# First attention of a two-layer block: the value matmuls in blocks of eight key tiles in place of four

## The edit

The ring of exponentials has eight slots in place of four. Two quads are issued back to back after every fourth unit, in place of one after every second; the last two of a head fall into unit 1 of the next head, as one did before. The number of matmuls, exponentials and reductions is the same. ScalarE's wait for a free slot (it names `PSLOTS`) moves with the ring.

```diff
-PSLOTS = 4
+PSLOTS = 8
+VQ = 2
...
                 for place, (kind, dh, k) in enumerate(PLAN[u]):
-                    if place == len(PLAN[u]) // 2 and u % 2 == 1 and not (first and e == 0 and u < 2):
-                        yield ("values", u // 2 - 1)
+                    if place == len(PLAN[u]) // 2 and u % (2 * VQ) == 1 and not (first and e == 0 and u < 2 * VQ):
+                        for q in range(VQ):
+                            yield ("values", u // 2 - VQ + q)
...
             if last and e == NB - 1:
-                yield ("values", UNITS // 2 - 1)
+                for q in range(VQ):
+                    yield ("values", UNITS // 2 - VQ + q)
```

## The program it belongs to

```python
q = _rope(proj(Wq, bq))
k = _rope(proj(Wk, bk))
v = proj(Wv, bv)
scores = jnp.einsum('bhtd,bhsd->bhts', q, k) / scale
attn = jax.nn.softmax(scores, axis=-1)
out = jnp.einsum('bhts,bhsd->bhtd', attn, v)
```

## Baseline

| what | value |
|---|---|
| time, median of 3 runs | 7284.79 us (7281.6 to 7296.04) |
| the profiled execution's own time, its span | 7305.15 us, 7303.3 us |
| 300 to 1000 us: TensorE, VectorE, ScalarE busy, granted clock | 622.84, 535.11, 398.35 us; 0.86 |
| 1000 to 2000 us, the same | 947.99, 772.47, 622.29 us; 0.87 |
| 2000 to 3000 us, the same | 946.54, 782.10, 630.79 us; 0.89 |
| instructions of value matmuls in the first attention | 8192, 8 to a quad, so 1024 quads |
| of them from 1000 to 3000 us | 4780 |
| reductions of chunks by VectorE | 4096, mean 684 ns |

### Its profile

One profiled execution on the slowest core, in us unless ns is written; L12 is line 12 of the kernel. 1 busy time (PEld: TensorE's weight loads), 2 busy tenths in 40 slices (PEclk: granted clock), 3 DMA queues, 4 the chain that ended last, 5 costly groups with the idle time before them and its releaser, 6 DMA issues. The chain is left out here.

```text
span 7303.3 us, 103748 instructions
## 1 busy us (share of the span) xinstructions
PE 6518.1 (89%) x31272; PEld 3233.2 (44%) x31272; DVE 5018.0 (69%) x8970; ACT 3233.6 (44%) x3980; POOL 1854.8 (25%) x1290
## 2 busy tenths in 40 slices
PE   8699999999999999999999817689999999999898
PEld 4334444444444444444445315445554554555454
DVE  5488777777778778887832674366667767766765
ACT  2156666666666566666641203223333333333333
POOL 5300000000000000000001116535555555555555
PEclk8789888988889798998975857799999999999999
DMA  5411111111111111111012604433323323322321
GB/s 211 151 42 37 37 37 32 41 33 38 37 32 42 32 37 37 39 36 35 28 38 80 163 23 89 105 89 83 81 66 92 95 66 89 98 66 75 104 74 38
DMA packets 303481, 480.13 MB, mean 66 GB/s; under 512 B 99362, under 2 KB 177764, under 8 KB 284036
## 3 DMA queue, kind: packets, MB, share of 16 engines
q1 hardware_dynamic: 288516, 454.66, 21.4%
q0 software_dynamic: 14464, 18.97, 1.5%
HBM read 260.60 MB, written 109.08 MB: 51 GB/s over the span
## 5 line engine op out<-in xcount | busy, mean ns | idle before, releaser
L491 DVE TENSOR_REDUCE b_mx<-b_pm 128x1 f32<-128x512 f32 x4096 | 2555.4, 684 | 612.9 <-PE b_pm L423 612.0
L467 ACT ACTIVATE b_e<-b_ps 128x1024 f32<-128x1024 f32 x2048 | 1998.0, 1022 | 1276.3 <-PE b_ps L413 1257.7
L423 PE MATMUL b_pm<-b_k,b_q 48*128 48x512 f32 x4096 | 1637.3, 492 | 127.8 <-DMA b_v<-scratch_vs 60.1
L423 PEld LDWEIGHTS b_pm<-b_k,b_q 48*128 48x128 f32 x4096 | 753.9, 206 | 1575.1 <-DVE b_mx L491 1331.1
L413 PE MATMUL b_ps<-b_q,b_k 50*128 50x512 f32 x4096 | 1342.9, 465 | 39.0 <-issue 29.2
L441 PE MATMUL b_po<-b_e,b_v 128*32 128x512 f32 x8192 | 1240.1, 681 | 0.9 <-ACT b_e L467 0.6
L1627 ACT ACTIVATE d_e<-d_ps 128x1024 f32<-128x1024 f32 (+1 forms) x640 | 600.8, 939 | 1308.8 <-PE d_ps L1581 747.6
L1688 DVE TENSOR_REDUCE d_mx<-d_pm 128x1 f32<-128x512 f32 (+3 forms) x1280 | 736.4, 603 | 358.3 <-PE d_pm L1561 218.8
L1511 POOL TENSOR_TENSOR d_esum<-d_esum,d_e 128x1024 f32<-128x1024 f32 (+1 forms) x384 | 807.7, 2103 | 548.6 <-ACT d_e L1627 542.1
L597 POOL MEMSET c_ones<- 1x128 f32 x1 | 0.2, 194 | 3451.2 <-POOLq L235 3451.2
L413 PEld LDWEIGHTS b_ps<-b_q,b_k 50*128 50x128 f32 x4096 | 683.1, 208 | 85.6 <-issue 38.0
(11 more groups left out here) (171 smaller groups left out, 6687.1 us busy)
## 6 DMA issues: line engine op xcount, KB each, us to landing
d_xc<-scratch_x1t SPq DMA_DIRECT2D x128, 512.0 KB, 4.8
b_q<-scratch_qs SPq DMA_DIRECT2D x128, 256.0 KB
b_k<-scratch_ks SPq DMA_DIRECT2D x128, 256.0 KB
d_qq<-d_h SPq DMA_DIRECT2D x256, 128.0 KB
scratch_qs<-a_s SPq DMA_DIRECT2D x8, 2048.0 KB, 6.7
scratch_ks<-a_s SPq DMA_DIRECT2D x8, 2048.0 KB, 6.6
scratch_vs<-a_v SPq DMA_DIRECT2D x4, 4096.0 KB, 17.6
b_q<-scratch_qs SPq DMA_DIRECT2D x128, 128.0 KB
```

The lines of the kernel that those rows point to most:

```text
L423: pe.matmul(pm[:, :], Q[e % NB][rows, t * P:(t + 1) * P], K[e % NB][rows, c * CH:(c + 1) * CH], start=True, stop=True).then_inc(ring_ready, 1)
L467: nc.scalar.activation(E[:, k % PSLOTS, :], PS[k % 2][:, :], ACT.Exp, scale=HD ** -0.5).then_inc(e_ready, 1)
L491: nc.vector.reduce_max(MX[:, t, c:c + 1], pm[:, :], AX.X).then_inc(ring_read, 1)
```

## Timing with the edit

The kernel now needs 12.4% more time.

The changed kernel takes 8201.08 us (median of 4 runs, 8189.06 to 8218.41) where the kernel before took 7290.41 us beside it: a ratio of 1.124, with a 95% interval of 1.1196 to 1.1285. The profiled execution took 8189.06 us with a span of 8187.2 us, 883.9 us more than before. From the first value matmul to the last, the first attention grew from 3357 us (395.3 to 3752.4) to 4270 us (398.4 to 4668.0), so the whole of the loss lies there. The granted clock, taken over a whole execution, was 0.817 to 0.821 in the four runs of the changed kernel and 0.886 in the profiled execution of the kernel before.

What follows compares the result with a forecast made beforehand. VectorE was taken to set the pace at full clock, TensorE at half clock. 415 full-clock pairs lose 250 to 315 us, half-clock pairs gain at most some 15 us: about 7560 us, range 7420 to 7740 us.

Steps and rivals of the forecast that it cites:

- the one that took over the clock of the kernel before: First attention: at clock 0.87 to 0.89, about a quarter of the time, 480 of 2000 us, is at half clock.
- more time at half clock would push the other way: First attention: counter-risk named beside the rival of a faster kernel, given no size in us.
- a clock held up by longer bursts: First attention: rival, 285 us back, pair holds TensorE only 1.6 us, loss 184 us, ending at 7185 us; faster 0.09.
- VectorE starves when two quads stand together: First attention, full clock: two quads hold TensorE 2.0 us, VectorE starves about 1.2 us per four units, period 6.16 us.
- the saving that the forecast allowed for: First attention, full clock: a saved change of array layout might cut the added time from 0.76 to 0.6 us.
- 415 pairs: First attention: about 81% of the 1024 quads, in pairs at full clock, losing 250 to 315 us in all.
- Pairs at half clock: First attention, half clock: TensorE stays always busy and sets the pace; the pairs gain at most some 15 us.
- The ring: First attention: ScalarE keeps slack, and the longer ring of exponentials removes no wait.

## Review

### Why the prediction was wrong

The direction was right and the size was not: 7560 us was forecast, 7420 to 7740 the range, and 8201.08 us measured (the kernel before took 7290.41 us beside it).

**The main cause.** The step that failed is the one that took over the clock of the kernel before: about a quarter of the time at half clock (1.2 GHz), so that 81% of the quads run at full clock (2.4 GHz); a quad is the eight instructions of value matmuls over four key tiles. In the changed kernel half-clock time in the first attention went from 727 to 2086 us, the granted clock in its middle from 0.87 and 0.89 to 0.76 and 0.75, and only some 120 of 512 bursts of two quads ran wholly at full clock, where 838 of 1024 single quads had. From the start of one burst to that of the next, 502 of 511 pairs held time at both levels. What brought the clock down was TensorE waiting for VectorE: a chunk (a matmul whose row maxima VectorE takes) needs a buffer that VectorE gives back, and ahead of a burst five chunks now wait, 0.30 to 0.52 us each in a stretch of 4.1 us, where one wait of 0.52 us stood ahead of each single quad. The number that shows it: with each score matmul issued twice, which fills most of these waits (0.79 us a pair are left of 1.94) and leaves the pair's 5.95 us and VectorE's idle time as they are, the changed kernel took 7558.7 us, 642 us less with more work, at a clock of 0.94. With the two quads one unit apart, which leaves three such waits in 2.9 us and no burst of two, it took 7473.8 us. The forecast knew that "more time at half clock would push the other way", and gave it no price; the rival that it priced, a clock held up by longer bursts, is the opposite of what came.

**VectorE starves when two quads stand together.** This step held. Forecast was a pair of 6.16 us at full clock, perhaps 0.16 less; measured 5.95, with VectorE idle for 1.09 us. The two quads hold TensorE for 1.85 us and not twice 1.00, so the saving that the forecast allowed for is real and worth 0.15 us a pair; that it is a change of the array's layout that is saved, no run isolates. The forecast's 415 pairs at 5.95 - 5.38 = 0.57 us make 237 us, and the run with doubled scores, whose clock was up, ended 268 us above the kernel before (7558.7 - 7290.41). This split isn't exact: that run spent 432 us at half clock, less than the 727 of the kernel before, and its added matmuls cost time there.

**Pairs at half clock.** Forecast: they stay TensorE's and gain some 15 us in all. A pair took 8.86 us where two single periods took 8.32: after a burst of 3.57 us at half clock VectorE has run dry, and the eight chunks that follow take 5.29 us, near the pace of its reductions (8 x 0.62 = 4.96 us), so TensorE can't make up for it. This step failed too, by some 0.54 us a pair; only 7 of the 511 pairs were at half clock all through.

**The ring.** Forecast: it removes no wait. With the ring of eight alone, and single quads, the kernel took 7295.0 us, a ratio of 1.0011 (0.9987 to 1.0034). This held.

**The swing of the clock.** That short idle times of TensorE between groups of matmuls can make the clock swing is stated in the Trainium skill, "TensorE: Matmul & The Clock Gate", section "A second HAM failure mode: psum-queue depth-cycling": in a kernel that cycles through PSUM banks, "the PE micro-idles between MM groups frequently enough that HAM oscillates" (PE is TensorE, MM a matmul, and HAM what gates its clock). This case's trace agrees: the chunks cycle through three PSUM buffers, and as their waits grew from 1.04 to 1.94 us for four units at full clock the falls from 2.4 to 1.2 GHz went from 88 to 383.

What stays open is which property of the waits decides. In the changed kernel they are longer in sum, they stand in one stretch, and a burst of two quads follows them; each run that brought the clock back up altered more than one of these or left one as it was. That they stand in one stretch counts is suggested by the kernel before with its reductions slowed, so that it waits 0.76 us ahead of each single quad, 1.52 us for four units, at nearly the changed kernel's pace (5.90 us against 5.95). Its clock fell 91 times, 89 of them within 10 us after the start of an output step, the 17-column matmuls that TensorE does twice a head; so it was before the change (81 of 88), but not in the changed kernel (49 of 383). That kernel lost clock all the same, 1394 us at half clock and 7705.65 us in all, as the clock came back later, after 15 us on average in place of 8. At half clock TensorE waits there too, 4.40 us from quad to quad in place of 4.16; that this keeps the clock down, no run isolates. And with the reductions halved the changed kernel still took 7324.58 us against 6886.57 us for the kernel before treated alike: the burst then starves ScalarE, at 5.36 us a pair against 4.86, and half-clock time is 796 us against 252.

### What to carry to other kernels

Where one engine feeds another through a short ring, a block of other work in front of the feeder costs what it lasts beyond the ring: here three chunks of 0.62 us covered one quad of 1.00 us but for 0.21 us, and two of 1.85 us but for 1.09, which saved TensorE 0.15 us and cost 0.57 us a pair. Before taking over the clock of the kernel before, ask whether the change lengthens or gathers TensorE's waits, and price the forecast at the other level too; here that was the larger term: 642 us of some 911 went when most of the waits were filled. Quads one unit apart lost 2.7% and quads in succession 12.4%, so where work stands in TensorE's order can count for more than how much there is.

### What the runs showed that was not expected

A kernel with 4096 more matmuls ran 642 us faster, because the clock stayed at 2.4 GHz for longer: 432 us at half clock in place of 2086. And the clock falls without any long idle time: ahead of the fall between 2502.00 and 2508.63 us TensorE did chunks and scores with no wait of more than about half a microsecond, and the clock fell while the last two of those chunks ran, so that most of the burst behind them ran at 1.2 GHz (2.89 us in place of 1.85).
